# Eight-layer transformer kernel: attention projections merged into the attention blocks, causal values stored by half batch, expert pairs routed in two halves

## The diff under test

Each attention is now one block with its projection: both get their buffers from one scope, and `run_one_by_one` lets every engine run its program of the projection and then, without meeting the others, that of the attention. GpSimd clears the stack buffers and issues some first loads between its pieces of the projection (`ahead`), the DMA queue loads the first heads as soon as the first sequence's parts are in DRAM, and TensorE begins the scores once the last q, k and value banks are read (`wait_for_banks`). Causal values are stored by half sequence (2 MB) into `v_wide`, with a key tile's 64 values of a head contiguous, from two rooms that the attention later uses for `prob` and `acc`; ScalarE waits for all of these stores before its first exponential. The expert pairs are unrolled and routed in two halves of 16 tiles: transposes and logits of the second half run between the experts of the first 8 tiles, its routing between the sums of tiles 16 to 29; the copy from `xT_stationary` to `xT` is gone. The best experts' matrices have no place in SBUF until that layer, and its routing block loads them.

```diff
-    HB, L, C, T, YB = (0, 1), 2, 3, (4, 5), 4
+    HB, L, YB = (0, 1), 2, 4
+    HALVES = 2
+    HG, HT = GROUPS // HALVES, TILES // HALVES
+    W = HT * E
+    PREFIX, TOTAL = HALVES * W, HALVES * W + W
...
-                with pe.Fori(0, PAIRS) as b:
-                    for s in (0, 1):
-                        transpose(b * 2 + s, s)
-                    for s in (0, 1):
-                        g = b * 2 + s
-                        xTs_ready.wait(pe, g)
-                        for k in range(GT):
-                            op = nc.tensor.matmul(ps[:, L, cols((g * GT + k) * E, E)],
-                                                  xTs[:, s, k * P:(k + 1) * P], S.f0_wr[:], start=True, stop=True)
-                        op.then_inc(logits_mm.sem, 1)
...
+                transpose(0)
+                transpose(1)
+                for g in range(HG):
+                    logits(g)
+                    if g + 2 < HG:
+                        transpose(g + 2)
+                hidden(0)
+                count(0)
+                for g in range(GROUPS):
                     for k in range(GT):
-                        for half in (0, 1):
-                            if half == 0:
-                                y_added.wait(pe, g * GT + k - 2)
-                            for f in range(FC):
-                                op = nc.tensor.matmul(ps[:, YB + 2 * (k % 2) + half, :],
-                                                      hT[:, s, f, k * P:(k + 1) * P],
-                                                      S.f0_wd[:, f, half * GROUP:(half + 1) * GROUP],
-                                                      start=(f == 0), stop=(f == FC - 1))
-                            op.then_inc(y_mm.sem, 1)
-                        if k == 1 and more:
-                            hidden(g + 1, 1 - s)
-
-                xT_ready.wait(pe, GROUPS - 1)
-                hidden(0, 0)
-                pe.wait_ge(masked, 1)
-                count_matmuls(nc, S, ps[:, C, :], mask[:]).then_inc(counted, 1)
-                with pe.Fori(0, PAIRS - 1) as j:
-                    for s in (0, 1):
-                        experts(j * 2 + s, s)
-                experts(GROUPS - 2, 0)
-                experts(GROUPS - 1, 1, False)
+                        experts(g, k)
+                        if k == 1 and g + 1 < GROUPS:
+                            hidden(g + 1)
+                        if g < HG // 2:
+                            if k % 2 == 0:
+                                transpose(HG + 2 * g + k // 2)
+                            else:
+                                logits(HG + 2 * g + k // 2)
+                        if (g, k) == (HG - 1, 0):
+                            count(1)
...
+                for g in range(HG):
+                    evacuate(g)
+                exponentials(0)
+                gate(0)
+                for g in range(GROUPS):
+                    if g < HG // 2:
+                        evacuate(HG + 2 * g)
+                    if g + 1 < GROUPS:
+                        gate(g + 1)
+                    if g < HG // 2:
+                        evacuate(HG + 2 * g + 1)
+                    if g == HG // 2:
+                        exponentials(1)
...
+                def combine(half):
+                    dve.wait_ge(counted, half + 1)
+                    if half == 0:
+                        dve.wait_ge(carry_made, 3)
+                    else:
+                        c.run(nc.vector.tensor_copy(totals[:, :, 0], summed[:, :, HT]))
+                    c.run(nc.vector.tensor_copy(totals[:, :, 1:HT + 1], by_expert(ps[:, L, TOTAL:TOTAL + W])))
+                    c.run(nc.vector.tensor_tensor_scan(summed[:].rearrange("p e t -> p (e t)"),
+                                                       carry_on[:].rearrange("p e t -> p (e t)"),
+                                                       totals[:].rearrange("p e t -> p (e t)"), 0.0, ALU.mult, ALU.add))
...
+                for g in range(HG):
+                    normalize(g)
+                shift_logits(0)
+                pick_best(0)
+                pick_second(0)
+                combine(0)
+                normalize(HG)
+                for t in range(TILES):
+                    add_experts(t)
+                    if t in (1, 3, 5):
+                        normalize(HG + (t + 1) // 2)
+                    if t == HG // 2 * GT:
+                        shift_logits(1)
+                    if t == HG // 2 * GT + 2:
+                        pick_best(1)
+                    if t == HG // 2 * GT + 3:
+                        pick_second(1)
+                    if t == (HG - 1) * GT + 1:
+                        combine(1)
...
+def run_one_by_one(nc, *stages):
+
+    with nc.Block() as block:
+        @block.tensor
+        def _(pe):
+            for s in stages:
+                s.tensor(pe)
...
+    if wide:
+        v_out = v_room
...
+    def gpsimd(pool):
+        for n in (0, 1):
+            rest_ready[n].open(pool)
+            lo_ready[n].open(pool)
+        if ahead:
+            ahead.clear(pool)
+        for b in range(BATCH):
+            for s in (0, 1):
+                subtract(pool, b * 2 + s, s)
+            if ahead:
+                ahead.gpsimd(pool, b)
...
+            if wide and b >= 1:
+                dve.wait_ge(v_stored[b - 1][s], 16)
...
+                        nc.vector.tensor_tensor(v_view[s][:, w * GROUP // vd:(w + 1) * GROUP // vd, k, :],
+                                                ps[:, V + n % 4, :].rearrange("p (h d) -> p h d", d=vd),
+                                                bv[:, w * GROUP:(w + 1) * GROUP].rearrange("p (h d) -> p h d", d=vd),
...
+    def sync(sp):
+        for b in range(BATCH):
+            for s in (0, 1):
+                for n, dst in enumerate((S.q_parts, S.k_parts)):
+                    lo_ready[n].wait(sp, b * 2 + s)
+                    sp.dma_start(dst[bass.ds(b, 1), :, :, :, s * GROUP:(s + 1) * GROUP]
+                                 .rearrange("b a h d t -> (b h d) a t"), parts[:, s, n]).then_inc(parts_out[b][s], 16)
+                if wide:
+                    v_ready.wait(sp, (b * 2 + s) * VSTEPS + VSTEPS - 1)
+                    sp.dma_start(S.v_wide[b * H:(b + 1) * H, :, s * GT * vd:(s + 1) * GT * vd].rearrange("h p c -> p h c"),
+                                 v_out[s].rearrange("p (h c) -> p h c", h=H)).then_inc(v_stored[b][s], 16)
+            if not keep_v and not wide:
+                v_ready.wait(sp, b * 2 * VSTEPS + 2 * VSTEPS - 1)
+                sp.dma_start(S.v_heads[bass.ds(b * H, H), :, 0:vd * KTS].rearrange("h p c -> p h c"),
+                             v_out[b % 2][:].rearrange("p (h c) -> p h c", h=H)).then_inc(v_stored[b][0], 16)
+            if ahead:
+                ahead.sync(sp, b)
+
+    def wait_for_parts(eng, b):
+        for q in parts_out[b]:
+            eng.wait_ge(q, 32)
+
+    def wait_for_values(eng, b):
+        for q in v_stored[b]:
+            eng.wait_ge(q, 16)
+
+    def wait_for_banks(pe):
+        z_ready.wait(pe, 2 * GROUPS - 1)
+        v_ready.wait(pe, GROUPS * VSTEPS - 1)
...
+            project.wait_for_banks(pe)
+            run(pe, step)
...
+        def clear_first(pool):
+            clear(pool, 0)
+            clear(pool, 1)
+
+        def gpsimd_ahead(pool, b):
+            if b >= 2:
+                load_low(pool, Head(0, b - 2))
+            if b == BATCH - 1:
+                clear(pool, 2)
+                clear(pool, 3)
+
+        def sync_ahead(sp, b):
+            if b >= 2:
+                load(sp, Head(0, b - 2), b - 2)
...
+    prob_room = sb("prob", [P, RING * 2 * GROUP])
+    acc_room = sb("acc", [P, 2 * 2 * CH * GROUP])
+    v_room = [acc_room[:, 0:H * VD * GT], prob_room[:, 0:H * VD * GT]]
+    prob = prob_room[:].rearrange("p (r h n) -> p r h n", r=RING, h=2)
+    acc = acc_room[:].rearrange("p (s h c n) -> p s h c n", s=2, h=2, c=CH)
...
+            sp.dma_start(vs[slot][:], S.v_wide[bass.ds(i.times(2), 2), :, :].rearrange("a p n -> p a n")
+                         ).then_inc(loaded[slot], 16)
...
+                        v = vs[j.slot(4)][:, h, kt * VD:(kt + 1) * VD]
...
-                            v = vs[j.slot(4)][:, h, :].rearrange("p (d t) -> p d t", t=KTS)[:, :, kt]
...
+            for b in range(BATCH):
+                project.wait_for_values(act, b)
...
+        def clear_first(pool):
+            nc.gpsimd.memset(ones[:], 1.0).then_inc(cleared, 1)
+            clear(pool, 0)
+
+        def gpsimd_ahead(pool, b):
+            if b + 1 < BATCH:
+                clear(pool, b + 1)
+
+        def sync_ahead(sp, b):
+            if b >= 2:
+                load(sp, Head(0, b - 2), b - 2)
...
 def causal_attention(nc, S):
 
-    project_qkv(nc, S, S.a1_wq, S.a1_bq, LATENT ** -0.5, S.a1_wk2, S.a1_bk2, S.a1_wv, S.a1_bv, LATENT)
-    attend_pairs(nc, S)
+    space = scope(nc)
+    with space[0]:
+        attach, ahead, v_room = attend_pairs(nc, S, space)
```

(219 more changed lines are left out.)

1446 lines of the change are left out of this document (683 added, 763 removed).

## The computation

```python
x = x + L0_attn_a(norm(x))   # linear attention, elu feature map
x = x + L0_ffn(norm(x))      # 8 experts, top 2, capacity, silu(x @ w_gate.T) @ w_down[e].T
x = x + L0_attn_b(norm(x))   # full softmax attention, 16 heads of 8
x = x + L0_ffn(norm(x))
x = x + L1_attn_a(norm(x))   # causal softmax attention, keys and values of 64 a head
x = x + L1_ffn(norm(x))      # 8 experts, best one
x = x + L1_attn_b(norm(x))   # softmax over the axis of the row sums: sum(att) * v
x = x + L1_ffn(norm(x))

# L0_ffn
gates = softmax(x @ w_router.T)
topk_gates, topk_idx = top_k(gates, 2)
expert_mask = one_hot(topk_idx, 8).sum(axis=1)
position_in_expert = cumsum(expert_mask, axis=0) - 1
# pairs past the capacity are dropped, the gates renormalized
y = sum over e of combine[:, e] * (silu(x @ w_gate.T) @ w_down[e].T)

# L0_attn_b, L1_attn_a
probs = softmax(q @ k.T * scale)      # the second with a causal mask
out = (probs @ v) @ Wo + bo
```

## The kernel as it stood

| | us |
|---|---|
| median of 3 runs | 3310.96 |
| lowest, highest | 3310.6, 3314.94 |
| profiled execution | 3309.64 |
| its span | 3307.9 |

### Its profile

The page is one execution under the profiler, slowest core; times in us unless marked ns, Lnnn a source line. Parts: engine busy times, 40 slices in busy tenths (PEclk is TensorE's granted clock), DMA queues, the critical chain, the costliest instruction groups (busy, mean ns, idle before and its releaser), DMA issues. The chain is left out here.

```text
span 3307.9 us, 49216 instructions
## 1 busy us (share of the span) xinstructions
PE 2539.1 (77%) x12725; PEld 1095.9 (33%) x12907; DVE 2463.3 (74%) x4022; ACT 1835.5 (55%) x3590; POOL 1192.3 (36%) x1612
## 2 busy tenths in 40 slices
PE   5797699999998698589999999686834555555575
PEld 4543122222222543134444444285620111111454
DVE  6667788888885667787777777265368999999843
ACT  1212488888887111135555555403328999999532
POOL 1013433333331212258888888802640000000154
PEclk9799799999999599789999999896978999999688
DMA  5002322222222202622222222151121111110012
GB/s 174 0 0 68 87 72 76 77 71 76 76 71 67 76 0 80 228 66 68 78 79 81 78 70 81 56 182 45 42 90 52 33 33 32 32 32 29 9 52 80
DMA packets 183846, 223.37 MB, mean 68 GB/s; under 512 B 55088, under 2 KB 104496, under 8 KB 183216
## 3 DMA queue, kind: packets, MB, share of 16 engines
q1 hardware_dynamic: 144000, 192.41, 18.0%
q0 software_dynamic: 29696, 23.27, 2.9%
q10 hardware_dynamic: 9968, 5.51, 0.6%
HBM read 136.67 MB, written 83.76 MB: 67 GB/s over the span
## 5 line engine op out<-in xcount | busy, mean ns | idle before, releaser
L1101 DVE TENSOR_REDUCE neg_max<-ps 128x1 f32<-128x1024 f32 x512 | 602.4, 1220 | 89.1 <-PE ps L989 88.4
L1474 POOL TENSOR_TENSOR acc<-acc,prob 128x512 f32<-128x512 f32 (+3 forms) x640 | 578.3, 944 | 99.0 <-PE ps L1318 99.0
L1068 ACT ACTIVATE prob<-ps 128x512 f32<-128x512 f32 x1024 | 556.3, 602 | 87.6 <-PE ps L1003 74.2
L1903 DVE TENSOR_REDUCE neg_max<-ps 128x1 f32<-128x1024 f32 x512 | 579.3, 1209 | 5.4 <-PE ps L1886 5.4
L1926 ACT ACTIVATE ps<-ps,neg_max 128x1024 f32<-128x1024 f32 x512 | 557.2, 1088 | 9.7 <-DVE neg_max L1903 9.7
L1886 PE MATMUL ps<-k_stack,q_stack 128*128 128x512 bf16 x992 | 303.8, 386 | 291.5 <-ACT ps L1926 273.6
L1398 ACT ACTIVATE prob<-ps 128x512 f32<-128x512 f32 (+3 forms) x640 | 266.3, 477 | 258.4 <-PE ps L1302 126.9
L1443 DVE TENSOR_REDUCE neg_max<-ps 128x1 f32<-128x128 f32 (+7 forms) x512 | 388.1, 758 | 17.5
L1003 PE MATMUL ps<-q_stack,k_stack 128*128 128x512 bf16 x946 | 292.6, 386 | 6.9 <-ACT prob L1068 4.6
L1013 PE MATMUL ps<-prob,v 128*32 128x512 f32 x2048 | 280.6, 620 | 3.6 <-ACT prob L1068 0.7
L1441 DVE TENSOR_TENSOR ps<-ps,mask_qk 128x128 f32<-128x128 f32 x512 | 151.1, 295 | 157.5 <-PE ps L1275 157.0
(11 more groups left out here) (292 smaller groups left out, 3877.0 us busy)
## 6 DMA issues: line engine op xcount, KB each, us to landing
q_stack<-q_parts SPq DMA_DIRECT2D x576, 48.0 KB
k_stack<-k_parts SPq DMA_DIRECT2D x576, 48.0 KB
o_quads<-o_out SPq DMA_DIRECT2D x64, 256.0 KB
v_heads<-v_out SPq DMA_DIRECT2D x4, 4096.0 KB
v<-v_heads SPq DMA_DIRECT2D x32, 512.0 KB
o_pairs<-o_out SPq DMA_DIRECT2D x64, 256.0 KB, 5.8
num<-o_pairs SPq DMA_DIRECT2D x8, 2048.0 KB
q_parts<-parts SPq DMA_DIRECT2D x24, 384.0 KB
```

Source lines behind the costliest of these rows:

```text
L1068: nc.scalar.activation(prob[:, m % RING, :], ps[:, bank(m), :], ACT.Exp).then_inc(exped.sem, 1)
L1101: nc.vector.tensor_reduce(neg_max[:, i.slot(2), m:m + 1], ps[:, first:first + 2, :].rearrange("p b n -> p (b n)"), AX.X, ALU.max, negate=T ...
L1474: nc.gpsimd.tensor_tensor(sums, sums, weights(j, u, h), ALU.add).then_inc(added.sem, 1)
L1903: nc.vector.tensor_reduce(neg_max[:, i.slot(2), qt:qt + 1], ps[:, 2 * (qt % 4):2 * (qt % 4) + 2, :], AX.XY, ALU.max, negate=True).then_inc ...
```

## Timing with the edit

| | median us | lowest, highest |
|---|---|---|
| before (4 runs, same chip) | 3311.9 | 3310.6, 3314.94 |
| after (4 runs) | 3234.32 | 3231.56, 3235.01 |

The account below looks back on a forecast made before the run. Stages run one behind the other, each paying for the gap in front, with TensorE the limit behind the expert pairs' front; 69 - 8 + 8 + 32 = 101 us off 3311 gives 3210 us, range 3175 to 3255.

Parts of the forecast that it names:

- the gaps in front of the scores: All three attentions: TensorE idles 21.72, 33.70 and 17.87 us before the first score matmul; 69 of 73 us removed.
- 69 - 8 = 61: Attentions: 69 us of gaps removed, less 8 for clears and loads on GpSimd and the DMA queue during the projection.
- the cost only inside the projection: Attention projections: clears and loads now among the projection's own work cost an estimated 8 us.
- the contiguous causal values: Causal attention: contiguous values make weight loads shorter, 1 us for each of 32 pairs, 32 us saved.
- 24 of 48 weight loads: Causal attention: this many loads per pair of heads precede matmuls too short to hide them, up to 2 us a pair.
- the estimate was 120: Causal attention: load of 64 value columns, 203 ns strided, estimated at 120 ns once contiguous.
- 2 us a pair: Causal attention: upper saving from shorter loads, halved to 1 us because GpSimd is busy 84.86 of 100 us.
- Expert pairs: Both expert-pair layers: half the transposes and logits leave the front, net 4 us a layer, 8 in both.
- 13.5 forecast: Expert-pair layer front: 10.5 us of transposes and logits leave, plus 3 us from a vector chain on half-wide tiles.
- 9.5 forecast: Expert-pair layer behind the front: TensorE gets 5 us of work back, plus 4.5 us of stalls.
- 4.5 were counted: Expert-pair layer behind the front: 4.5 us of stalls for VectorE's second routing.
- Expert matrices loaded later: Best-expert layers: moving the expert matrices hides behind routing and gives nothing.

## Review

### Why the kernel became faster, and where the forecast missed

**The main cause: the gaps in front of the scores.** From the projection's last value add to the first score matmul the three attentions took 68.9 us together and now take 7.4: 61.5 of the 75 us between the two spans. It needs both halves of that part of the change. With early loads but a block end between projection and scores, 16.8 us were removed, and the kernel took 3271.4 us; with one block but late loads 23.5 us, and 3265.6; with both, 61.5 and 3234.3. A block end hides what early loads gain, because it waits for SyncE to issue them all (the scores began 1.9 and 2.1 us after its last issue in the causal and the row attention); without the block end, late loads are what the scores wait for. The clears moved to GpSimd and the dropped wait for the last stores to land are part of both runs; what each is worth alone was not measured.

Part of it is given back. The second head of the full attention and the second pair of the causal one are not ready when TensorE comes to them (3.1 and 6.5 us; the latter's 13 loads stand in one DMA queue behind the last 2 MB stores and take 14.9 us to issue), and the three projections are 1.0, 2.8 and 1.4 us longer than with separate blocks (for the causal one, against the kernel before with the new layout). Net the gaps gave 61.5 - 9.6 - 5.2 = 46.7 us. The forecast was 69 - 8 = 61: the mechanism held, but it assumed that the gap closes wholly (7.4 us are left, 4.5 of them in the full attention, where the first head's values land last), and counted the cost only inside the projection (8 us, 5.2 measured) and not at the second head and pair (9.6).

**The step that failed: the contiguous causal values, 32 us forecast, 12.4 measured in the pipeline.** The forecast said that 24 of 48 weight loads of a pair of heads stand before matmuls too short to hide them. The load did become shorter, 203 to 136 ns (the estimate was 120). But the matmuls come in bunches of eight, and a bunch became 0.06 to 0.09 us shorter whether its matmuls have 512 columns (2.00 to 1.94 us) or 256 and 128 (0.94 to 0.87): as much as one load of the eight lost. It was lost between the first two matmuls and the next two (0.33 to 0.27 us in the narrowest bunch), while the distance to the last four stayed at 0.22. So only the first loads of a bunch are exposed, and the others cost next to nothing even among the narrowest matmuls. Nor was the number of loads the number of waits: the matmuls of the two heads go side by side, with loads that begin within 0.01 us of each other, so 24 loads are 12 load times. Their records show it too: 1280 loads of 203 ns make 260 us, and the profile has them busy for 111.4. The forecast halved its 2 us a pair on account of GpSimd; no such limit shows in the trace, where the pipeline became shorter by just what TensorE's busy time did. Six exposed load times of 67 ns make 0.40 us a pair; the pairs came every 21.79 us and now every 21.38. The busy time of weight loads fell by 44.4 us, and TensorE's and the pipeline's by 12.4 each. The run with the layout alone, 3292.7 us against 3312.6, shows 12.7 in the pipeline. The Trainium skill, "TensorE: Matmul & The Clock Gate", in its section on the architecture of the array, says that TensorE's queue can pull weight loads ahead of matmuls in flight; the trace agrees, as the loads behind a bunch's first two took 0.02 us at most off a bunch when they became shorter. As for the load's own time, the Trainium skill, "SBUF — State Buffer", in its section on Door 1, says that each access that crosses to a new 16-byte line pays, and that fp32 may stride by up to 4 elements for free. The stride here was 8 elements; its 203 ns against 136 contiguous agree.

The layout gave one thing that was not in the sum: VectorE's value adds write runs of 64 contiguous values and took 0.69 us instead of 1.09, which made the causal projection 5.8 us shorter when nothing else was changed. Altogether the layout is worth 18 us by the stage (947.2 to 929.5 us).

**Expert pairs: 8 us forecast, 13.6 measured.** The forecast was that half of the preparation leaves the front of a layer and that part of it comes back as TensorE's work and stalls behind it. Right in kind, too low. The front of the first layer lost 14.6 us (13.5 forecast: half the transposes and logits, and a shorter routing chain), and 7.9 us came back behind it (9.5 forecast): 5.7 of TensorE's work, and just 2.2 of stalls where 4.5 were counted. That front ran at a granted clock of 0.58 and 0.59, and what moved out of it now runs at 1.00 (2.4 GHz). With only the old expert pairs put back the kernel was 13 us slower, 3247.4 us.

**Expert matrices loaded later: nothing, as forecast.** The first best-expert layer took 203.7 us before and 202.9 after.

**The sum.** 46.7 for the gaps, 18.2 for the layout (12.4 and 5.8) and 13.6 for the expert pairs make 78.5; less 1.8 us of the linear attention and some 1.5 at the attentions' ends it is 75, the difference of the spans. The forecast had 101: 14 us too many for the gaps (most of it the second head and pair and what is left of the gaps) and 14 for the layout (20 too many in the pipeline, 5.8 from the adds not counted), 6 too few for the expert pairs, and nothing for those last 3 us.

What stays open: the linear attention, whose code did not change, took 106.3 us instead of 104.5. Its granted clock was 0.89 instead of 0.99 in the stretch from 30 to 60 us, but other runs with the same code there do not follow the clock alone: with two blocks an attention it was 1.00 and the layer took 103.8 us, with the first pairs loaded earlier 0.83 and 105.2. The cause was not isolated.

### What to carry to other kernels

A gap between two blocks has two locks, the meeting of the engines and the loads behind it, and each may be worth little alone: take both off before you judge, and then look at the second unit of work, whose loads stand in the same queue. Price a faster weight load by the loads that are exposed, here only the first in a run of eight matmuls, and not by their number or busy time; the length of a wide and of a narrow run in the trace, before and after a change of the load, tells which ones are. Preparation that is serial and in front of a stage bound by TensorE can be worth taking apart: here the half that moved inside cost 7.9 us, 5.7 of it TensorE's own work, against 14.6 gained in front.

### What the runs showed of the hardware

- In a run of eight fp32 matmuls, even of 256 and 128 columns, what a load of 64 columns lost (203 to 136 ns) appeared once, not eight times (0.94 to 0.87 us), and ahead of the third matmul (0.33 to 0.27 us behind the first).
- VectorE's add of 128 x 512 fp32 from PSUM took 0.69 us writing eight runs of 64 contiguous elements and 1.09 us writing every eighth element.
- The issue of a smaller DMA right behind a 2 MB store in the same queue took 5.1 to 6.0 us when 13 loads had been issued in the 22 us before, and 1.7 to 1.9 us when none had. Moving loads ahead in that queue took 6.9 us off one place and put 4.9 on another.
